# Two matmuls of constants in each step of a blocked tridiagonal reduction

## What was changed

Each step gets two float32 matmuls of the identity with constant columns, whose result nothing reads. One stands ahead of the wait for the u row, with min(3k, 256) columns; one stands at the end of each step but a panel's last, ahead of the wait for the next x row, with k columns. Both write into a PSUM bank that takes the panel's update only at its end.

```diff
+            constants = plane[:, 0:2, :].rearrange("p a n -> p (a n)")
+
+            def spin(width):
+
+                if width:
+                    t.matmul(psum[:, UPDATE_BANK + 3, 0:width], ident, constants[:, 0:width], start=True, stop=True)
+
             t.wait_ge(S("tri_started"), 1)
...
                                 t.matmul(psum[SPAN * i:SPAN * i + PER, bank, live], dots[rows, of * PER:of * PER + PER], pair_rows[rows, 0, live],
                                          start=False, stop=True).then_inc(S(ready), 1)
+                    spin(min(3 * k, 2 * N))
                     t.wait_ge(S("u_row"), k + 1)
...
                         t.wait_ge(S("base_in"), k + 1)
                         column(k + 2, after, after, None, False)
+                        spin(k)
```

## What the kernel has to compute

```python
def _L2_gnn_ref(features, A, W0, b0, W1, b1):
    deg = jnp.sum(A, axis=-1)
    d_isqrt = jax.lax.rsqrt(deg)
    Lap = deg[..., :, None] * jnp.eye(n) - A
    Lap_norm = d_isqrt[..., :, None] * Lap * d_isqrt[..., None, :]
    _, U = jnp.linalg.eigh(Lap_norm)
    agg = jnp.einsum('bmn,bmd->bnd', U, features)
    h = jax.nn.relu(jnp.einsum('bnd,hd->bnh', agg, W0) + b0)
    out = jnp.einsum('bnh,oh->bno', h, W1) + b1
    return jnp.einsum('bnm,bmo->bno', U, out)
```

## The kernel as it stood

| | before |
|---|---|
| time, median of 3 runs | 1850.25 us (1848.46 to 1852.16) |
| profiled execution, span of its slowest core | 1849.4 us (the cores: 1836.6 to 1849.4) |
| VectorE busy over the span | 1584.8 us, 86% |
| TensorE matmul busy over the span | 750.8 us, 41% |
| ScalarE busy over the span | 332.5 us, 18% |
| mean granted TensorE clock of this core | 0.589 |
| granted clock 46 to 92, 92 to 185, 185 to 278 us | 0.93, 0.91, 0.65 |
| granted clock 278 to 648 us | 0.50 |
| turning of the u row, 128 x 128, ns: least, median, most | 327, 475, 477 |

### Profiler output for the unedited kernel

How to read it: one execution, slowest core, us unless ns; L and a number is a source line. 1 busy time by engine, 2 the same in 40 slices (tenths; PEclk the granted TensorE clock), 3 DMA queues, 4 the chain that set the end, 5 groups by cost and what they waited for, 6 DMA issues and landing times.

```text
span 1849.4 us, 34638 instructions; the slowest of 8 cores (1836.6 to 1849.4 us)
## 1 busy us (share of the span) xinstructions
PE 750.8 (41%) x9305; PEld 575.0 (31%) x9305; DVE 1584.8 (86%) x13050; ACT 332.5 (18%) x1624; POOL 11.5 (1%) x17
## 2 busy tenths in 40 slices
PE   5777888887777169504850000011021002100007
PEld 2445566666666144204840000011011001100006
DVE  7888877777777889999999999989879897998982
ACT  1222222222222342232321111000000000000004
POOL 0000000000000000001000000000000000000000
PEclk9998755555555568755565555555555555555558
DMA  4000000000000000000000000000000100002000
GB/s 141 2 3 2 3 2 2 2 3 2 3 2 3 1 1 1 1 1 1 2 1 1 1 1 1 1 4 0 15 1 1 29 0 0 0 1 58 0 0 12
DMA packets 12218, 14.00 MB, mean 8 GB/s; under 512 B 4243, under 2 KB 10862, under 8 KB 11510
## 3 DMA queue, kind: packets, MB, share of 16 engines
q1 hardware_dynamic: 12022, 11.79, 2.3%
HBM read 11.11 MB, written 0.67 MB: 6 GB/s over the span
## 4 chain that ended last, share of the span: by engine, by line
DVE 70%; PE 21%; issue 5%; DMA 2%; ACT 2%; SPq 1%; DVEq 0%; ACTq 0%
PE psum L2139 5%; DVE leaf_lanes L749 4%; DVE leaf_lanes L758 3%; PE psum L2190 2%; PE psum L2135 2%; DVE leaf_lanes L759 2%; DVE early L1188 2%; PE psum L2163 2%; PE psum L2196 2%; PE psum L2128 1%; DVE dots L349 1%; DMA early<-rows_dram 1%; DVE early L1230 1%; DVE gs L364 1%; DVE history L365 1%
## 5 line engine op out<-in xcount | busy, mean ns | idle before, releaser
L1421 PE MATMUL psum<-plane,g_key 8*128 8x8 f32 x3 | 0.8, 256 | 281.4 <-DVEq L878 281.4
L749 DVE TENSOR_TENSOR_SCAN leaf_lanes<-leaf_lanes 128x11 f32<-128x11 f32 x600 | 112.4, 187 | 0.1
L1455 PE MATMUL psum<-plane,early 128*128 128x128 f32 x24 | 5.8, 424 | 252.1 <-DVE early L1352 145.2
L758 DVE RECIPROCAL leaf_lanes<-leaf_lanes 128x4 f32<-128x4 f32 x600 | 105.3, 176 | 3.0 <-DVE leaf_lanes L603 0.2
L1421 PEld LDWEIGHTS psum<-plane,g_key 8*128 8x128 f32 x3 | 0.5, 163 | 283.4 <-DVEq L878 283.4
L759 DVE COPY leaf_lanes<-leaf_lanes 128x4 f32<-128x4 f32 x600 | 87.2, 145 | 0.1
L2139 PE MATMUL psum<-u_rows,select 128*128 128x122 f32 (+47 forms) x316 | 85.4, 361 | 0.0
L1444 PE MATMUL psum<-plane,g_rows 8*128 8x8 f32 x12 | 2.2, 254 | 201.7 <-DVEq L1149 201.7
L1455 PEld LDWEIGHTS psum<-plane,early 128*128 128x128 f32 x24 | 4.7, 223 | 252.8 <-issue 252.8
L2190 PE MATMUL psum<-plane,u_rows 128*128 128x128 f32 x126 | 54.6, 433 | 59.2 <-DVE u_rows L371 58.6
L2139 PEld LDWEIGHTS psum<-u_rows,select 128*128 128x128 f32 x316 | 76.1, 295 | 0.0
(11 more groups left out here) (710 smaller groups left out, 3384.7 us busy)
## 6 DMA issues: line engine op xcount, KB each, us to landing
early<-rows_dram SPq DMA_DIRECT2D x1, 1536.0 KB, 10.0
plane<-planes SPq DMA_DIRECT2D x1, 1344.0 KB, 12.2
front_weights<-conv2T SPq DMA_DIRECT2D x1, 1088.0 KB
early<-rows_dram SPq DMA_DIRECT2D x1, 1024.0 KB, 4.8
early<-rows_dram SPq DMA_DIRECT2D x2, 384.0 KB, 7.1
adj_n<-adj SPq DMA_DIRECT2D x1, 512.0 KB, 5.1
adjT_n<-adjT SPq DMA_DIRECT2D x1, 512.0 KB, 8.9
f_x<-x SPq DMA_DIRECT2D x1, 512.0 KB, 8.2
```

The lines of the kernel that those rows point to most:

```text
L749: n_c = lp.go(v.tensor_tensor_scan(link(l_out, j), link(l_link, j), link(l_link, j, TO), 0.0, ALU.mult, ALU.add))
L758: lp.go(v.reciprocal(inverses(i), over(l_out[:, j, 0, IS_P:IS_P + 2], 2, 1)))
```

## Measured

The kernel now needs 1.2% more time.

The changed kernel takes 1872.66 us (median of 4 runs, 1868.35 to 1875.24) against 1850.41 us before on the same chip: ratio 1.0116, 95% interval 1.0101 to 1.0131, slower by 22 us. The profiled execution has a span of 1866.6 us on its slowest core, 3; the cores lie between 1850.3 and 1866.6.

A forecast was written before the change was run, and what follows sets the result against it. VectorE sets the pace while TensorE runs at full clock; at half clock, 4.1 windows with 8.2 us excess at dots and 7.0 at roots give at most 62 us. Six tenths, 37 us, gave 1813 us, range 1795 to 1852.

The forecast's parts named there:

- Half clock makes VectorE wait for TensorE: Reduction to tridiagonal form: VectorE's waits grow from 0.6 to 8.8 us at the dots, 1.8 to 8.8 at the roots.
- The way to slower that came true: Last 60 steps: clock stays at half, wide matmuls overrun gaps by about 0.2 us each; about 1862 us; slower: chance 0.16.
- the 37 us that the forecast expected full clock to give back: Half-clock stretch, about 215 to 598 us: six tenths of at most 62 us of excess waits at dots and roots.
- that the matmuls would hold full clock for most of the stage: Reduction: two added matmuls per step keep TensorE busy as rows shrink, where the clock stayed at 0.50 from about 215 us.
- its factor of six tenths: Share of the 62 us counted as gain, as shorter rows leave some waits and boundaries still drop the clock: 37 us.
- that the matmuls fit into TensorE's idle time: Each step: added matmuls should fit where TensorE was idle, 0.51 us ahead of the u row, 0.48 ahead of the x row.
- what one added matmul takes: Added matmuls at u and x rows: 128 columns take 0.33 us at full clock, 0.48 at half; up to twice 0.48 at u row.

## Looking back

### Why the prediction was wrong

**The main cause of the 22 us is the late half of the reduction.** From step 70 on TensorE ran at half clock nearly all the time, and there the two added matmuls made each step longer: step 70 to step 125 took 275.7 us instead of 248.0 (medians of the cores). With the matmuls in steps 70 to 125 alone the kernel took 1879.64 us, 29.2 us more than before; in steps 0 to 69 alone it took 1840.8 us, 9.6 us less. The two parts give 19.6 us together, of the 22.3 measured.

**What the forecast had right.** Half clock makes VectorE wait for TensorE, and matmuls of constants can keep the clock up. Before step 70 the changed kernel gained 14 us. With unread matmuls put into TensorE's waits at panel ends as well, the clock of the slowest core was 0.98 from 278 to 370 us, and VectorE did not wait for the dots there at all, against 8.3 us in that window before. The way to slower that came true, that the clock stays at half and the wide matmuls overrun the gaps, was named, but at 0.2 us a step and 1862 us; measured were about 0.5 us a step (27.7 us over 55 steps). How much of the 37 us that the forecast expected full clock to give back is there to be had was not measured, as no run held full clock to the end of the reduction.

**First step that failed: that the matmuls would hold full clock for most of the stage.** The profiled core was at 0.85 from 185 to 278 us, 0.74 to 370 us and 0.50 after it. The clock was lost at panel ends, where TensorE waits for the copied pair rows and for VectorE's update: on that core each of the nine falls, from 55.6 to 342.3 us, lies within 2.5 us of the end of such an update. The kernel before already had such falls, at 51.8, 123.5, 161.1 and 195.2 us of its profiled core, each for 6.8 to 10.2 us, where the forecast read the clock as 1.00 while the rows were wide; it left room for them only in its factor of six tenths. These rows are TensorE's waits in the changed kernel, 278 to 370 us (total us, times, longest):

```profile
PE psum L2178 <- DVE anode L358: 2.0, 2, 1.0
...
PE psum L2226 <- ACT pair_rows L2098: 0.8, 2, 0.4
```

The change put nothing at those waits. With unread matmuls put there beside those of the change, the kernel took 1835.56 us, 37.1 us less than the change. At those waits alone, without the change, it took 1850.73 us, the same as before. So both kinds of gap had to be filled: from 278 to 370 us the clock, as a median of the 8 cores, was 0.50 with the panel ends alone filled, 0.77 with the change alone and 1.00 with both. The Trainium skill, "TensorE: Matmul & The Clock Gate", Part 1, says that the gate knows only half and full rate; the trace agrees, with stretches at 0.50 and at 1.00 and none between in the reduction, so that 0.74 is time at both.

**Second step that failed: that the matmuls fit into TensorE's idle time.** At full clock they did: with the panel ends filled beside the change, VectorE never waited for the dots from 278 to 370 us. At half clock they did not. The forecast rested on 0.48 us idle ahead of the x row, read from one step at half clock. That x row is the first after a panel's start and not like the others. TensorE's waits for the x row in the kernel before, 92 to 185 us and then 370 to 463 us, show it:

```profile
PE psum L2135 <- DVE x_rows L386: 7.1, 17, 0.7
...
PE psum L2135 <- DVE x_rows L386: 1.0, 2, 0.5
```

At full clock, in the first row, TensorE waits for the x row in nearly every step, 17 times in 93 us. At half clock it does so twice in about 21 steps: it is the one that comes late. The timeline of the kernel before says why, VectorE first and then TensorE in the same step:

```profile
486.86 0.23 DVE L371 TENSOR_SCALAR u_rows<-x_rows,gs 128x31 f32<-128x31 f32 x1
487.93 0.25 DVE L386 SCALAR_TENSOR_TENSOR x_rows<-x_rows,gs,gvec 128x26 f32<-128x26 f32 x1
```

```profile
487.15 0.47 PE L2190 MATMUL psum<-plane,u_rows 128*128 128x128 f32 x1 [0.65 <-DVE u_rows L371]
487.42 0.47 PE L2196 MATMUL psum<-pair_rows,plane 128*128 128x26 f32 x2
487.70 0.61 PE L2139 MATMUL psum<-u_rows,select 128*128 128x26 f32 x2
488.24 0.27 PE L2128 MATMUL psum<-plane,anode 128*2 128x26 f32 x8
488.44 0.47 PE L2135 MATMUL psum<-plane,x_rows 128*128 128x128 f32 x1
```

VectorE has the x row at 488.18 us (487.93 + 0.25). TensorE is then still busy with what follows the u row, and turns it at 488.44. A matmul put between lines 2128 and 2135, the new column and the turning of the x row, therefore lies on the path of the step. Alone in the late steps it cost 21.5 us, 0.44 us in each of the 49 steps that have one; the matmul at the u row, where 0.65 us are idle, cost 11.6 us alone, though it is the longer one.

**The term that was mis-sized: what one added matmul takes.** It was priced by the turning of 128 columns, 0.33 us at full clock and 0.48 at half, and doubled for 256. The added matmuls show as two instructions each, with a weight load for each (468 and 468 in the page for 234 matmuls), where a turning is one. At half clock they took 1.22 us with 256 columns, 0.73 with 91 and still 0.66 with 48. At full clock 256 columns took 0.70 us (core 0 of the run with the panel ends filled as well):

```profile
398.30 0.70 PE L2146 MATMUL psum<-plane 128*128 128x256 f32 x2
```

That the time falls by much less than the columns fits with what halving the columns of the late steps gave: the kernel still took 1869.85 us, with 20 of the 29 us lost.

**What stays open** is what ends the full clock after both kinds of gap are filled: it fell on every core, at 367 us on one and past 400 us on the others, and no run here tells what sets it off. Nor does one tell why, in the changed kernel, the clock came back within 3 to 21 us of the earlier falls, and then, from a fall near step 70 or 78 on, stayed at half for 89 us on three cores and for 290 us or more on five. No run filled both kinds of gap in the steps before 70 alone, which is where the gain lies: with both filled throughout, step 70 was reached 22.8 us earlier than before, and the steps after it took 4.5 us more. That the halved columns at the u row alone would fit was seen in one step of a trace and was not tried by itself.

### What to carry to other kernels

Matmuls that only keep the clock up have to be priced at the lower clock as well, in the wait where they stand: if the clock falls all the same, they take longer there (1.22 instead of 0.70 us for 256 columns), and a wait that was there at full clock can be gone (17 waits for the x row at full clock, 2 at half). Read the idle time ahead of the very instruction over a whole stretch at that clock, by its count of waits, and not from one row. And look for the gap that drops the clock before filling the gaps that are easiest to see; here filling the short waits at panel ends was worth 37 us beside the change, and nothing without it.

### What the runs showed of the hardware that was not expected

Short waits of TensorE at a panel's end went with a fall of the clock. From 92 to 185 us the longest such waits of the changed kernel's profiled core were 1.3 and 0.5 us, and the clock was 0.89 as a median of the 8 cores; with unread matmuls put into those waits beside the change it was 0.99. And once at half, the clock could stay there although TensorE was recorded as busy nearly all the time: on the slowest core of that run, 88.95 of 93 us at a clock of 0.50 from 370 to 463 us, after 79.87 of 92 us at 0.98 in the window before. There it stayed at half for 290 us; on three other cores of that run it came back once, for 17 us.
